# A maximum over partitions taken from GpSimd to TensorE and VectorE, and mask set-up moved behind the first gathers

### What is the reference?

```python
xn = layernorm(x)
Wh = (xn @ W.T + b).reshape(N, 4, 64)
alpha_src, alpha_dst = einsum('nhd,hd->nh', Wh, a_src), einsum('nhd,hd->nh', Wh, a_dst)
e = leaky_relu(alpha_src[idx_i] + alpha_dst[idx_j], 0.2)
ex = exp(e - segment_max(e, idx_i)[idx_i])
att = ex / segment_sum(ex, idx_i)[idx_i]
gnn = segment_sum(att[:, :, None] * Wh[idx_j], idx_i)
x = x + gnn.reshape(N, 256) + mix(xn)
x = x + ffn(layernorm(x))       # shared MLP + top 2 of 4 experts by softmax gates
```

### What was edited?

GpSimd no longer takes the maximum. TensorE transposes `ad_max` to [8, 128] in PSUM, VectorE takes the maximum of each row, scales the 8 x 8 identity by it, and TensorE multiplies a [8, 128] matrix of ones with it, so that each partition gets all eight maxima; VectorE copies them to `ad_top`. The masks `expert_rows` and `lower` are set up after lot 0's gathers instead of first.

```diff
+        ones_8, top_8, of_all = sb("ones_8", [2 * H, P]), sb("top_8", [2 * H, 2 * H]), sb("of_all", [2 * H, 1])
...
         def _(pool):
             g = nc.gpsimd
-            g.memset(expert_rows[:, :], 1.0).then_inc(s_pool, 1)
...
-            g.memset(lower[:, :, :], 1.0).then_inc(s_pool, 1)
...
-            pool.wait_ge(s_max, 2)
-            g.partition_all_reduce(ad_top[:, :], ad_max[:, :], P, sh["RMAX"]).then_inc(s_top, 1)
...
             gathers(0, 0)
+            g.memset(expert_rows[:, :], 1.0).then_inc(s_pool, 1)
+            pool.wait_ge(s_pool, 1)
+
+            g.affine_select(out=expert_rows[:, :], in_=expert_rows[:, :], compare_op=ALU.is_ge, fill=0.0, base=0,
+                            pattern=[[1, NE * EH2]], channel_multiplier=-EH2).then_inc(s_pool, 1)
+            pool.wait_ge(s_pool, 2)
+            g.affine_select(out=expert_rows[:, :], in_=expert_rows[:, :], compare_op=ALU.is_gt, fill=0.0, base=EH2,
+                            pattern=[[-1, NE * EH2]], channel_multiplier=EH2).then_inc(s_set, 1)
+
+            g.memset(lower[:, :, :], 1.0).then_inc(s_pool, 1)
+            pool.wait_ge(s_pool, 3)
+            g.affine_select(out=lower[:, :, :], in_=lower[:, :, :], compare_op=ALU.is_gt, fill=0.0, base=0,
+                            pattern=[[1, NE], [-1, NE]], channel_multiplier=0).then_inc(s_set, 1)
             pool.wait_ge(s_plan, 1)
             collect(pool, sweep_gathers)
...
+            pe.wait_ge(s_max, 2)
+            t.transpose(f0[0:2 * H, 0:P], ad_max[:, :], ident[:, :]).then_inc(s_top, 1)
+            pe.wait_ge(s_max, 3)
+            t.matmul(f1[:, 0:2 * H], ones_8[:, :], top_8[:, :], start=True, stop=True).then_inc(s_top, 1)
             pe.wait_ge(s_plan, 1)
...
+            v.memset(ones_8[:, :], 1.0)
             dve.wait_ge(s_top, 1)
+            step(v.tensor_reduce(of_all[:, :], f0[0:2 * H, 0:P], AX.X, ALU.max))
+            v.tensor_scalar(top_8[:, :], ident[0:2 * H, 0:2 * H], of_all[:, 0:1], None, ALU.mult).then_inc(s_max, 1)
+            dve.wait_ge(s_top, 2)
+            step(v.tensor_copy(ad_top[:, :], f1[:, 0:2 * H]))
```

More of the change, by code:

```diff
@@ L968, in _ @@
             g = nc.gpsimd
-            g.memset(expert_rows[:, :], 1.0).then_inc(s_pool, 1)
[L970 to L976, removed]
-            g.memset(lower[:, :, :], 1.0).then_inc(s_pool, 1)
-            pool.wait_ge(s_pool, 3)
-            g.affine_select(out=lower[:, :, :], in_=lower[:, :, :], compare_op=ALU.is_gt, fill=0.0, base=0,
-                            pattern=[[1, NE], [-1, NE]], channel_multiplier=0).then_inc(s_set, 1)
-            pool.wait_ge(s_max, 2)
-            g.partition_all_reduce(ad_top[:, :], ad_max[:, :], P, sh["RMAX"]).then_inc(s_top, 1)
             due = [pool.alloc_register(f"due_col{l}") for l in range(LOTS)]
@@ L1716, in graph_layer @@
             "blk_dram": nc.dram_tensor("blk_dram", (P * BLK_COLS,), I32, kind="Internal").ap(),
-            "RMAX": bass.bass_isa.ReduceOp.max,
         }
```

### What does the profiler show before the change?

How to read it: one execution, slowest core, us unless ns; L and a number is a source line. 1 busy time by engine, 2 the same in 40 slices (tenths; PEclk the granted TensorE clock), 3 DMA queues, 4 the chain that set the end, 5 groups by cost and what they waited for, 6 DMA issues and landing times.

```text
span 2962.4 us, 40040 instructions
## 1 busy us (share of the span) xinstructions
PE 2122.5 (72%) x10624; PEld 1440.8 (49%) x10625; DVE 1874.9 (63%) x4274; ACT 857.5 (29%) x1458; POOL 2055.8 (69%) x2150
## 2 busy tenths in 40 slices
PE   0003883577778797886978778887778787787977
PEld 0002552455645555565554555555545555455553
DVE  8997552565755747567575675756656757557473
ACT  8301441132222223322232322323223223322222
POOL 0047776777777777777777777777777777777760
PEclk6556997698989888998989889898889998898887
DMA  6001221544444444444444444444444444444471
GB/s 198 0 4 29 78 71 52 133 107 123 104 107 127 108 129 106 115 120 106 129 105 114 120 108 129 106 115 119 108 108 127 108 130 106 107 128 106 130 87 18
DMA packets 271786, 305.49 MB, mean 103 GB/s; under 512 B 164504, under 2 KB 211118, under 8 KB 271342
## 3 DMA queue, kind: packets, MB, share of 16 engines
q0 software_dynamic: 98016, 251.62, 32.8%
q1 hardware_dynamic: 140104, 18.08, 4.1%
q10 hardware_dynamic: 33480, 33.36, 3.5%
HBM read 276.27 MB, written 26.62 MB: 102 GB/s over the span
## 4 chain that ended last, share of the span: by engine, by line
POOL 31%; PE 25%; issue 13%; DVE 9%; DMA 2%; ACT 2%; ACTq 1%; POOLq 0%; DVEq 0%; SPq 0%; another core or an unknown queue 0%
POOL gathered L993 31%; PE sum_banks L1067 9%; PE f_banks L1086 7%; DVE gathered L1505 2%; DMA gathered<-table,col 1%; PE turned L1037 1%; PE f_banks L1205 1%; DVE onehot L1478 1%; PE f_banks L1109 1%; DVE stats L1618 1%; PE f_banks L1206 1%; PE f_banks L1108 1%; ACTq L847 1%; PE scores L1050 1%; PE f_banks L1111 1%
## 5 line engine op out<-in xcount | busy, mean ns | idle before, releaser
L993 POOL DMA_INDIRECT gathered<-table,col x1872 | 1801.5, 962 | 572.6 <-issue 567.3
L1067 PE MATMUL sum_banks<-gathered,onehot 128*128 128x260 f32 x3744 | 1059.0, 432 | 0.0
L1067 PEld LDWEIGHTS sum_banks<-gathered,onehot 128*128 128x128 f32 x3744 | 756.5, 213 | 149.3 <-issue 13.7
L1505 DVE TENSOR_TENSOR gathered<-gathered,scores 128x512 f32<-128x512 f32 x940 | 582.8, 681 | 8.1
L1487 DVE TENSOR_REDUCE scored<-scores 128x64 f32<-128x192 f32 x235 | 83.7, 356 | 602.9 <-PE scores L1050 485.6
L1246 ACT COPY onehot_t<-turned 128x1024 bf16<-128x1024 bf16 x236 | 238.8, 1012 | 644.7 <-PE turned L1037 635.2
L292 POOL DMA_INDIRECT edge_list<-payload,pos x244 | 236.7, 970 | 248.4 <-DVE pos L436 171.0
L1050 PE MATMUL scores<-t,onehot_t 128*128 x1880 | 121.5, 179 | 272.4 <-DVE gathered L1505 207.0
L1478 DVE TENSOR_TENSOR onehot<-scores,col 128x1024 f32<-128x1024 f32 x236 | 287.7, 1219 | 1.0
L1050 PEld LDWEIGHTS scores<-t,onehot_t 128*128 128x128 bf16 x1880 | 97.2, 99 | 376.4 <-issue 368.6
L1250 ACT ACTIVATE gathered<-e 128x32 f32<-128x32 f32 x235 | 54.0, 230 | 633.6 <-DVE e L1493 633.4
(11 more groups left out here) (327 smaller groups left out, 2507.0 us busy)
## 6 DMA issues: line engine op xcount, KB each, us to landing
gathered<-table,col POOLq DMA_INDIRECT x1880
xn_batch<-xn ACTq DMA_DIRECT2D x13, 512.0 KB, 4.4
x_all<-in_x SPq DMA_DIRECT2D x1, 6144.0 KB
x_batch<-in_x ACTq DMA_DIRECT2D x12, 512.0 KB
out<-xf ACTq DMA_DIRECT2D x12, 512.0 KB
edge_list<-xn_all SPq DMA_DIRECT2D x2, 2176.0 KB, 14.0
edge_list<-payload,pos POOLq DMA_INDIRECT x244
col<-edge_list SPq DMA_DIRECT2D x236, 8.0 KB, 2.4
```

The costliest lines, as they stand in the source:

```text
L993: g.indirect_dma_start(gathered[:, l, t, :], None, sh["table"], bass.IndirectOffsetOnAxis(ap=col[l][:, t // G, t % G, 0:1], axis=0)).then_ ...
L1067: last = t.matmul(sum_banks[:, ds(banks_of[g], 1), 0:TB].rearrange("p a w -> p (a w)"), onehot[:, l % 3, g * G + k, :], gathered[:, l, g * ...
L1505: v.tensor_tensor(value, value, wgt_psum[:, tiles, :].unsqueeze(3).broadcast_to([P, G, H, HD]), ALU.mult).then_inc(s_mul, 1)
```

### How fast was the old version?

| | |
|---|---|
| median of 3 runs | 2958.03 us (2954.34 to 2962.71) |
| profiled execution | 2964.27 us, its span 2962.4 us |
| PE (TensorE) busy | 2122.5 us, 72% |
| DVE (VectorE) busy | 1874.9 us, 63% |
| ACT (ScalarE) busy | 857.5 us, 29% |
| POOL (GpSimd) busy | 2055.8 us, 69% |
| chain that ended last | POOL 31%, PE 25%, issue 13%, DVE 9% |

### Faster or slower?

Run time stayed within half a per cent, down by 0.25%.

The changed kernel takes 2951.67 us (median of 11 runs, 2948.55 to 2953.86), the one before in 11 runs beside it 2958.98 us (2954.34 to 2962.71). The ratio is 0.9975, with a 95% interval of 0.9966 to 0.9985: 7.3 us less, where 4.0 us were forecast. That gain lies between 4.4 and 10.1 us by the interval. The traces put 2 to 3 us of it at the start of the edge stage and about 3.7 us at its end.

The account below looks back on a forecast made before the run. GpSimd was taken to bound the kernel, by its 1,872 edge-stage gathers and by when they start. The first sweep gather's 4.0 us gain came off 2958.0, giving 2954 us, range 2946 to 2961.

Parts of the forecast that it names:

- The first switch: Ahead of GpSimd's maximum over partitions: 5.62 us of idle time, taken for setting up the custom instruction, was to go.
- The first gather's start: Start of the edge stage: the first gather waits only for its column and starts at about 499.0 instead of 504.62.
- The masks' price behind the gathers: Between the first lot's gathers and the first sweep gather: the masks, moved there, cost their 1.6 us.
- the sum: Whole kernel: the first sweep gather's gain of 4.0 us, 510.9 instead of 514.95, taken off 2958.0 gives 2954.0 us.
- The new chain doesn't bind: Transpose to copy: estimated 2 us, maxima at about 500.3, plan at about 503, while GpSimd gathers until 509.
- The way to slower: Edge stage's 1,872 gathers: issue time between them grows 5 ns, +9 us less 4 gained; twice that 2972 us; chance 0.07.

### Why was the prediction right in direction and short in size?

The main cause of the measured 7.3 us is that GpSimd's maximum over partitions was a custom instruction whose code had to be switched in and out again, and the change removes both switches. Each is a pair of configuration instructions in GpSimd's queue and then an idle time: 5.6 us ahead of the maximum, at 498 us, and 17.7 us ahead of the first `tensor_tensor` operation that followed it, which stood at the other end of the kernel, at 2881 us. Taking the second switch off the path was worth about 5.0 us by itself; the rest belongs to the start.

- **The first switch: right.** The 5.62 us of idle time ahead of the maximum were taken for its set-up, and they are gone. The Trainium skill, "GPSIMD Engine Reference", section "2.1 Instruction dispatch", says that the first call of freshly loaded GpSimd code pays a load of about 6 us that shows as no instruction in the profile. The trace agrees for the maximum (5.6 us); for the switch back the runs give 7.4 us with no gathers in flight and 14.7 to 18.6 us behind a row of them, and there the measurement decides.
- **The first gather's start: nearly.** It was to wait only for its column and start at about 499.0. It started at 499.87: 4.75 us gained, not 5.6. The column's transfer began 0.3 us later than in the trace of before (497.13 for 496.83) and took 2.0 us, and the gather began about 0.7 us after that, where the step allowed 0.15.
- **The masks' price behind the gathers: too small.** The two masks, now set up between lot 0's gathers and the first sweep gather, which all later gathers follow, were priced at their own 1.6 us. They took that, and they pushed GpSimd's reading of the plan out from under the gathers, which left 1.42 us of idle time instead of 0.30. With the masks put first again in the changed kernel, the first sweep gather came 10.07 us behind the first gather instead of 12.79, though the whole time showed no difference that can be measured (0.9970 of the kernel before, against 0.9975). So the sweep gather gained 2.3 us, where the sum had 4.0. The move of the masks is no cause of the gain: made alone, with the maximum left on GpSimd, the kernel took 2961.84 us against 2960.68, no difference that can be measured.
- **The new chain doesn't bind: right.** Its inputs, the two halves of `ad_max`, were ready at 498.4 and `ad_top` was written from 500.04 on, close to the estimated 500.3, while GpSimd gathered until 509.7.
- **The step that failed is the sum, because it ended at the start of the stage.** It had no term for the switch back. The trailing tensor operation stood idle for 17.7 us, held up the last eight gathers, and by them VectorE's last reduction of the scores by 3.7 us (2909.81 instead of the 2906.13 at which TensorE's scores were there). With that operation merely put behind the last gathers, and the maximum left on GpSimd, the kernel took 2955.06 us against 2960.68: 5.0 us less by the ratio, interval 2.4 to 7.7. With a tensor operation put right behind the maximum, the switch back took place there, in 7.4 us, and the tail had none; the kernel took 2964.51 us.
- **The sum as it should have been:** 2.3 us from the start, which the last gather of the loop still shows (2.4 us sooner), and 3.7 us from the tail make 6.0 us, against 7.3 measured, interval 4.4 to 10.1. The start's part was not timed by itself; the 7.3 us less the 5.0 that the tail was worth leave 2.3 as well. That the forecast of 4.0 us came as near as it did is in part luck: its start was 1.7 us too large, and the missing tail was 3.7 us.
- **The way to slower**, more issue time between gathers, did not come: the idle time put down to issue was 568.6 us over all 1,872 gathers after 567.3, and a gather took 963 ns after 962. (With their issue time the gathers of the kernel before make 2.37 ms, 1801.5 + 567.3 us, not 2.35; nothing hangs on it.)

The signs stood in the trace of before: an idle time of 17.7 us with no releaser, ahead of an operation of 0.19 us on the engine that binds, and the same pair of configuration instructions as ahead of the maximum.

### What carries over to other kernels?

Price a custom GpSimd instruction like this one by the idle time ahead of it and ahead of the next operation on that engine that needs the other code (here `tensor_tensor`, but not `memset`, the affine select or the gathers), however far down the kernel that stands; look in the engine's queue for every pair of configuration instructions. If it must stay, let the operation that pays the switch back stand where nobody waits for GpSimd: here that alone was worth about 5 us. And before small work is moved behind a long queue of gathers, look at what it pushes out of their shadow; register reads of the engine's sequencer count too (here 1.1 us in the trace, too little to show in the whole time).

### What did the runs show of the hardware that was not expected?

The switch back has no fixed price: 7.4 us with no gathers in flight, and 14.7, 17.7 and 18.6 us at the end of the loop, with a backlog of gathers. That it waits for their transfers fits these numbers, and fits that the lot before was released by its gathers at 2900.28 and the operation ran at 2898.77; with the operation put behind the last gathers it ran at 2901.15, 3.7 us after that release (2897.46). No run separates it from other reasons. And not every GpSimd operation needs the switch: in the kernel with the masks moved alone, `memset` and affine selects ran behind the maximum with no idle time ahead of them, while the tensor operation at the end still waited for 18.6 us.
